# ScalarE takes the turned-probability and token-row copies from VectorE in a relation-attention stage

**Profiler page.** One profiled execution on the slowest core, in us unless ns is written; L12 is line 12 of the kernel. 1 busy time (PEld: TensorE's weight loads), 2 busy tenths in 40 slices (PEclk: granted clock), 3 DMA queues, 4 the chain that ended last, 5 costly groups with the idle time before them and its releaser, 6 DMA issues. The chain is left out here.

```text
span 1976.6 us, 28672 instructions
## 1 busy us (share of the span) xinstructions
PE 1558.4 (79%) x9832; PEld 1123.0 (57%) x9832; DVE 932.3 (47%) x2480; ACT 685.4 (35%) x2089; POOL 624.8 (32%) x606
## 2 busy tenths in 40 slices
PE   4527761988926677665989999999889999999997
PEld 3316651877825566542555555555566667776664
DVE  5633441111128999952776777767712221111242
ACT  3213220111104555551666566656622111111110
POOL 0001233000048877741444444434530500001500
PEclk7667875999957878766898999989979999999998
DMA  2133418567520000005776667666752104440100
GB/s 62 46 103 112 136 50 267 197 234 259 177 81 8 15 13 11 8 10 160 227 208 179 193 198 203 199 185 193 237 163 85 46 11 135 150 150 29 47 16 19
DMA packets 188892, 238.34 MB, mean 121 GB/s; under 512 B 30130, under 2 KB 176050, under 8 KB 188268
## 3 DMA queue, kind: packets, MB, share of 16 engines
q1 hardware_dynamic: 179820, 226.56, 37.7%
q0 software_dynamic: 8960, 10.35, 1.8%
HBM read 170.02 MB, written 69.82 MB: 121 GB/s over the span
## 5 line engine op out<-in xcount | busy, mean ns | idle before, releaser
L1518 POOL TENSOR_TENSOR f_sc<-f_sc,f_mask 112x1500 f32<-112x1500 f32 x64 | 199.0, 3110 | 304.7 <-DVE f_sc L1793 304.7
L1702 ACT ACTIVATE f_sc<-f_sc,f_nmax 112x375 f32<-112x375 f32 x256 | 153.8, 604 | 7.0 <-DVE f_nmax L1801 7.0
L1609 PEld LDWEIGHTS ps<-f_ident,f_sc 112*125 112x125 f32 x768 | 97.3, 194 | 83.0 <-issue 64.9
L2288 DVE TENSOR_TENSOR g_h<-ps,g_sil 128x448 f32<-128x448 f32 x64 | 40.0, 625 | 206.0 <-ACT g_sil L2161 205.9
L1609 PE MATMUL ps<-f_ident,f_sc 112*125 112x112 f32 x768 | 120.3, 295 | 13.9 <-ACT f_sc L1702 7.1
L1793 DVE TENSOR_TENSOR f_sc<-ps,f_rel_in 112x750 f32<-112x750 f32 x128 | 115.5, 933 | 32.8 <-PE ps L1554 32.5
L1801 DVE CUSTOM_DVE_ANT_0 f_sc<-f_sc,ps 112x375 f32<-112x375 f32 x256 | 122.8, 536 | 0.0
L2161 ACT ACTIVATE g_sil<-ps 128x448 f32<-128x448 f32 x64 | 34.8, 544 | 249.1 <-PE ps L2056 249.1
L1022 POOL TENSOR_TENSOR d_rel<-d_coef,d_rp 112x448 f32<-112x448 f32 x128 | 119.5, 953 | 5.3 <-DVE d_rp L1343 5.3
L1695 ACT ACTIVATE f_pt<-ps 125x448 f32<-125x448 f32 x192 | 96.3, 534 | 71.2 <-PE ps L1609 70.8
L2056 PE MATMUL ps<-xt,sg 128*128 128x448 f32 x256 | 108.5, 547 | 0.9 <-ACT g_yd L2177 0.6
(11 more groups left out here) (370 smaller groups left out, 3208.1 us busy)
## 6 DMA issues: line engine op xcount, KB each, us to landing
c_w<-in_L_ffn_W SPq DMA_DIRECT2D x42, 1024.0 KB
rel<-f_rel_out SPq DMA_DIRECT2D x64, 658.0 KB, 4.3
f_rel_in<-rel SPq DMA_DIRECT2D x64, 656.2 KB, 5.9
g_rg<-in_L_ffn_rg SPq DMA_DIRECT2D x8, 1024.0 KB, 11.4
g_ru<-in_L_ffn_ru SPq DMA_DIRECT2D x8, 1024.0 KB, 12.7
g_rd<-in_L_ffn_rd SPq DMA_DIRECT2D x8, 1024.0 KB, 10.8
b_ct<-in_ctx_T SPq DMA_DIRECT2D x16, 375.0 KB
b_cr<-in_ctx SPq DMA_DIRECT2D x16, 375.0 KB
```

What stands on the lines that cost most here:

```text
L1518: nc.gpsimd.tensor_tensor(part, part, mask[:, n % 2, :].unsqueeze(1).broadcast_to([S, 4, C]), ALU.mult).then_inc(s["mul"], 1)
L1609: mm = nc.tensor.transpose(ps[0:CP, t, r * S:(r + 1) * S], sc[:, 4 * g + r, c * CP:(c + 1) * CP], ident[:, :])
L1702: op = nc.scalar.activation(sc[:, h, :], sc[:, h, :], ACT.Exp, bias=nmax[:, h:h + 1], scale=-1.0, accum_out=rsum[:, b % 2, head:head + 1])
```

**Old kernel.**

- measured time, median of 3 (lowest to highest): 1968.61 us (1965.08 to 1970.71)
- the profiled execution's own time, its span: 1978.35 us, 1976.6 us
- 600 to 900 us of the span (this stage): VectorE busy: 247.04 us
- the same: GpSimd, TensorE, ScalarE busy: 216.57, 196.27, 151.76 us
- the same: granted TensorE clock: 0.76
- nine steps, from the `xt` copy at 652.49 us to that at 814.50 us: 162.0 us, 18.0 us a step

**Task.**

```python
x = _layernorm(x + _L0_ffn_ref(...))          # token rows, formed at the stage's start
q, k, v = heads(x @ Wq.T + bq), heads(x @ Wk.T + bk), heads(x @ Wv.T + bv)
attn_scores = jnp.einsum('bihd,bjhd->bhij', q, k) / scale
li, lj = x @ rel_W[:, :d].T, x @ rel_W[:, d:].T
relation_probs = softmax(li[:, :, None, :] + lj[:, None, :, :] + rel_b)
bias = jnp.einsum('bijk,hk->bhij', relation_probs, logical_bias)
gate = sigmoid(x @ gate_W.T + gate_b)
attn_weights = softmax(attn_scores + gate * bias)
out = einsum('bhij,bjhd->bihd', attn_weights, v) @ Wo.T + bo
x = _layernorm(x + out)
```

**Change tried.** Four copies of turned probabilities and the token-row copy on ScalarE.

`turned` on ScalarE now takes all four groups, with the bank and the semaphore chosen by the group's parity. Group 1 is copied after `rt`, group 3 after group 2. The `xt` copy becomes the last item of ScalarE's step, after `re`; it waits for TensorE's turn of the token rows. VectorE loses its three copies, and TensorE's list is as it was.

```diff
 def turned(b, g):
-    act.wait_ge(s["t_act"], 2 * b + g // 2 + 1)
+    act.wait_ge(s[("t_act", "t_dve")[g % 2]], 2 * b + g // 2 + 1)
     if g == 0 and b:
         act.wait_ge(s["pv"], b)
-    nc.scalar.activation(pt[:, g, :, :], ps[0:S, A_BANK, 0:4 * S]..., ACT.Copy).then_inc(s["pt_act"], 1)
+    nc.scalar.activation(pt[:, g, :, :], ps[0:S, (A_BANK, V_BANK)[g % 2], 0:4 * S]..., ACT.Copy).then_inc(s[("pt_act", "pt_dve")[g % 2]], 1)
...
         nc.scalar.activation(rt[:, :, :], ps[:, A_BANK, 0:DK * S]..., ACT.Copy).then_inc(s["rt"], 1)
+    if live(n - 1):
+        turned(n - 1, 1)
...
         turned(n - 1, 2)
+        turned(n - 1, 3)
     if live(n + 2):
         act.wait_ge(s["rd"], n + 3)
         nc.scalar.activation(re[:, n % 2, :, :], rd[:, n % 2, :, :], ACT.Exp).then_inc(s["re"], 1)
+    if live(n + 3):
+        act.wait_ge(s["xt"], n + 4)
+        nc.scalar.activation(xt[:, (n + 3) % U, :, :], ps[:, ROW_BANK, 0:DK * S]..., ACT.Copy).then_inc(s["xt_sb"], 1)
...
 # VectorE
-    if live(n - 1):
-        drain_turned(n - 1, 1)
...
-    if live(n - 1):
-        drain_turned(n - 1, 3)
...
-    if live(y):
-        dve.wait_ge(s["xt"], y + 1)
-        nc.vector.tensor_copy(xt[:, y % U, :, :], ps[:, ROW_BANK, 0:DK * S]...).then_inc(s["xt_sb"], 1)
```

More of the change, by code:

```diff
@@ L1200, in turned @@
                 def turned(b, g):
-                    act.wait_ge(s["t_act"], 2 * b + g // 2 + 1)
+                    act.wait_ge(s[("t_act", "t_dve")[g % 2]], 2 * b + g // 2 + 1)
                     if g == 0 and b:
                         act.wait_ge(s["pv"], b)
-                    nc.scalar.activation(pt[:, g, :, :], ps[0:S, A_BANK, 0:4 * S].rearrange("p (h s) -> p h s", h=4), ACT.Copy).then_inc(s["pt_act"], 1)
+                    nc.scalar.activation(pt[:, g, :, :], ps[0:S, (A_BANK, V_BANK)[g % 2], 0:4 * S].rearrange("p (h s) -> p h s", h=4), ACT.Copy).then_inc(s[("pt_act", "pt_dve")[g % 2]], 1)
                 for n in range(-3, B + 2):
@@ L1234, in _ @@
                         nc.scalar.activation(re[:, n % 2, :, :], rd[:, n % 2, :, :], ACT.Exp).then_inc(s["re"], 1)
+                    if live(n + 3):
+                        act.wait_ge(s["xt"], n + 4)
+                        nc.scalar.activation(xt[:, (n + 3) % U, :, :], ps[:, ROW_BANK, 0:DK * S].rearrange("p (k s) -> p k s", k=DK), ACT.Copy).then_inc(s["xt_sb"], 1)
             @block.vector
@@ L1251, in _ @@
                 dve.wait_ge(s["vzero"], 1)
[L1253 to L1257, removed]
                 for n in range(-3, B + 2):
@@ L1346, in _ @@
                         nc.vector.tensor_scalar(x[:, o % KX, :], x[:, o % KX, :], agg2[:, o % U, 0:1], agg2[:, o % U, 3:4], ALU.subtract, ALU.mult).then_inc(s["x4"], 1)
-                    if live(y):
-                        dve.wait_ge(s["xt"], y + 1)
-                        nc.vector.tensor_copy(xt[:, y % U, :, :], ps[:, ROW_BANK, 0:DK * S].rearrange("p (k s) -> p k s", k=DK)).then_inc(s["xt_sb"], 1)
 CW = C + 1
```

**Predicted.** It took VectorE's list as the apparent limit, with the copies' gain mostly spent on exponentials now in series; a step of 18.2 us, 0.2 us more over some 16 steps, adds 3 us: 1972 us, range 1954 to 1986.

**Effect.** New time over old: 0.9963, so close to no change.

The changed kernel took 1961.74 us (median of 20 runs, 1955.37 to 1979.35) and the kernel before 1969.6 us (median of 20 runs): ratio 0.9963, interval 0.9945 to 0.9982, faster by 0.37%, or some 7 us. The profiled execution took 1962.06 us, its span is 1960.3 us.

The account below looks back on a forecast made before the run.

Parts of the forecast that it names:

- The term that was mis-sized: On VectorE, right before the token-row normalisation: removing the group 3 copy shortens the way there by 0.61 us.
- the two steps that it read: Two steps before the change: normalisation end to next group 0 took 7.47 us in one, an estimated 5.2 us in another.
- From the normalisation to group 0: After the change: turn and its copy, about 1.0 us, plus 16 ScalarE exponentials in series, 5.95 us, giving 7.0 us.
- The prediction's second step: Step with 4.28 us from normalisation to turn, an estimated 5.2 us to group 0: new loop 1.2 us longer.
- The first step: Step from 799.89 to 818.42 us, 7.47 us from normalisation to group 0: new loop 0.61 + 0.47 = 1.1 us shorter.
- The clock: On TensorE: idle time moves before the slow relation columns (2.45 us); the low clock may then hold through keys and queries.
- The other side: Strongest case for faster: clock stays up, loop closes at about 16.9 us, time 1951 us; chance of faster 0.30.
- VectorE as the limit: VectorE has little idle time, so its list is the apparent limit; the change takes some 1.6 us a step off it.

**Why the prediction was wrong.**

The prediction was 1972 us, with steps 0.2 us longer; the kernel came out at 1961.74 us against 1969.6 us, with steps of 17.65 us against 18.07. A step is one pass of the stage's lists, one sequence further, measured from one copy of the turned reciprocals (`rt`) on ScalarE to the next and averaged over eleven.

**The main cause.** VectorE's copy of group 3, the last of the four groups of turned probabilities, stood right ahead of the token-row normalisation, and TensorE's turn of the token rows waits for that. With that copy alone moved to ScalarE the kernel took 0.9960 of the time before (0.9938 to 0.9982), as much as the whole change (0.9963). With the copy left on VectorE and only put behind the normalisation it took 0.9956 (0.9933 to 0.9980). So the place of one copy gives the gain, and no instruction has to leave VectorE for it. VectorE's busy time fell even in that exchange, from 181.18 to 170.44 us in the eleven steps, as the normalisation (0.978 to 0.402 us) and the `rp` product behind it (1.018 to 0.492 us) ran shorter.

**The term that was mis-sized.** The prediction took 0.61 us off the way to the normalisation, the copy's own length. It did not ask why the normalisation took 0.91 and 1.04 us in the two steps that it read. In the one it started 0.37 us behind an add on GpSimd, in the other 0.05 us behind a multiply (starts 810.04 and 720.68 us). GpSimd's rows in these steps of before:

```profile
809.67 1.13 POOL L1027 TENSOR_TENSOR d_rel<-d_rel 112x448 f32<-112x448 f32 x1
```
```profile
720.63 1.89 POOL L1022 TENSOR_TENSOR d_rel<-d_coef,d_rp 112x448 f32<-112x448 f32 x2
```

The add ran to 810.80 us and the normalisation to 810.95; the first of the two multiplies (0.94 us) ran to 721.57 us and the normalisation to 721.72. Each time it ended 0.15 us behind GpSimd. In the changed kernel it starts at 788.80, as GpSimd's add ends (787.68 + 1.14 = 788.82), or, as at 752.69 us, ahead of the add, and takes 0.40 us in all eleven steps. In the steps with slow key multiplies (1.9 us) its end moved from 11.15 us behind the `rt` copy (10.11 + 1.04) to 9.96 us (9.56 + 0.40), by 1.2 us and not by 0.61. The Trainium skill (SBUF — State Buffer, "Who interferes with whom") says that VectorE in a two-port mode, which `tensor_scalar` can enter, and GpSimd take one pair of ports in turns, each for a whole instruction. The trace agrees for GpSimd's adds and multiplies of 112x448: 0.40 us when the normalisation is free of them, 0.90 to 1.04 us when it starts under one. It doesn't show for a GpSimd operation of one column: one had begun 0.02 us before the normalisation at 788.80 us and ran for 0.55 us, and the normalisation took its 0.40 us.

**How the place reaches the step.** Two ways are seen. In six of the eleven steps before, GpSimd stood still for `rp`, which VectorE makes behind the normalisation (total in us, times, longest):

```profile
POOL d_rel L1022 <- DVE d_rp L1343: 2.0, 6, 0.3
```

In five of these six steps, GpSimd's `rx` (the widened reciprocals that TensorE turns) came last. With group 3's copy moved, or only exchanged, that wait is gone and `rx` is ready 16.6 to 16.7 us behind the `rt` copy in such steps, and not 17.1. In the other steps ScalarE's copy of group 0 came last, and its way leads over the normalisation, the token-row copy and the value multiplies.

**From the normalisation to group 0.** Predicted 7.0 us, measured 6.71 us (789.20 to 795.91). The order of things was right: the exponentials now wait for the token-row copy. The prediction's second step took 17.73 us before (group 0 from 709.24 to 726.97 us) and was to take 1.2 us more, 18.9 us. The longest steps after took 17.98 us: 0.6 us of the difference is the normalisation's own stretch, 0.3 us this term. The first step, of 18.53 us, was to lose 1.1 us and come to 17.4; the shorter steps after took 17.3 to 17.6 us, but by another limit, GpSimd's `rx`. That the figure is near is luck: the normalisation's stretch, taken too long, and the missing GpSimd offset each other there. With `rx` put first on GpSimd, nine of the eleven steps took 17.1 us.

**The clock.** The prediction feared that the low clock would hold through keys and queries. It did not get worse: their multiplies took 30.4 us in the eleven steps before and 28.8 after, and the granted clock went from 0.79 to 0.83. TensorE's idle time did move ahead of the reciprocal turn, and the relation columns stayed slow (2.45 us in most steps), but the value multiplies fell from 17.9 to 12.3 us. The higher mean clock isn't what the gain needs: with groups 1 and 3 alone moved, and with group 3 only exchanged, it was 0.79 as before.

**The other side, and what stops the gain.** The prediction's case for a faster kernel had steps of 16.9 us and 1951 us. The steps stop at 17.65 us: in four of eleven ScalarE's copy of group 0 comes last, and in seven GpSimd's list, whose `rx` stands behind a relation group and ends after ScalarE is ready. The prediction had no term for GpSimd. With `rx` put first the step fell to 17.00 us and the time to 0.9928 of before (0.9904 to 0.9952).

**VectorE as the limit.** The prediction called VectorE's list the apparent limit from its little idle time (91% busy: 181.18 of 198.81 us). The Trainium skill (Perfetto Trace Analysis, "Optimizing Scalar/DVE Operations") says that with VectorE saturated, giving work to ScalarE may make sense. Here it mattered what was given away: the whole change took 1.58 us a step off VectorE's busy time and the step fell by 0.42 us; group 1's copy alone, 0.53 us of it, gave 0.22 us; and exchanging two instructions gave 0.53 us with none given away, while VectorE's busy time fell by 0.98 us.

**What stays open.** By the traces, the step is shorter without the token-row copy's move (17.43 us) than with it (17.65 us); the times (0.9978 and 0.9963) have overlapping intervals and don't confirm it. How much of the gain is the copy's 0.61 us and how much the shorter normalisation was not tried apart. Nor was the share of the value multiplies, which lie on the way to group 0 where the token-row copy stays on VectorE: 17.9 us in the eleven steps before, 14.5 with the exchange.

**What to carry to other kernels.**

In a software pipeline of several engines, look for the one instruction that another engine waits for, and ask what stands right ahead of it in its engine's list; exchanging the two may give all that moving the work to another engine gives. Where an instruction takes 0.4 us in one place and 1.0 us in another, on the same shape, look at what the other engines do at that moment: its price on the way can change when it is moved. When one engine's work is lightened, work out the loop through each of the others before a gain is forecast: here GpSimd was next.

**What the runs showed of the hardware that was not expected.**

VectorE's 112x256 normalisation takes 0.40 us alone; in the eleven steps of these kernels it takes 0.90 to 1.26 us when it starts under a 112x448 operation of GpSimd, and the longer time reads as busy time, not as a wait. When the token-row normalisation got out of GpSimd's way (0.978 to 0.402 us on average), the output normalisation met it: 0.786 to 1.168 us with the two instructions exchanged, 1.110 us in the changed kernel. In the exchange that gives back part of the gain, as the token-row copy stands right behind it: in the steps with slow key multiplies the token-row normalisation ended 1.2 us earlier and the token-row copy began 0.4 us earlier (13.3 us behind the `rt` copy for 13.7).

Who starts first matters. When the normalisation is first, it keeps its 0.40 us and GpSimd's add pays little; in the changed kernel:

```profile
752.69 0.40 DVE L1332 TENSOR_SCALAR d_x<-d_x,d_agg 112x256 f32<-112x256 f32 x1
...
752.85 1.24 POOL L1027 TENSOR_TENSOR d_rel<-d_rel 112x448 f32<-112x448 f32 x1
```

The add took 1.24 or 1.25 us in the seven steps of this kind, and 1.13 or 1.14 us mostly elsewhere.
